# Three unread matmuls between the averaging product and the queries' product

**Profiler page.** How to read it: one execution, slowest core, us unless ns; L and a number is a source line. 1 busy time by engine, 2 the same in 40 slices (tenths; PEclk the granted TensorE clock), 3 DMA queues, 4 the chain that set the end, 5 groups by cost and what they waited for, 6 DMA issues and landing times. The chain is left out here.

```text
span 8803.7 us, 102835 instructions
## 1 busy us (share of the span) xinstructions
PE 6314.4 (72%) x30290; PEld 2534.8 (29%) x30290; DVE 6682.1 (76%) x7810; ACT 4408.5 (50%) x5988; POOL 5536.3 (63%) x2731
## 2 busy tenths in 40 slices
PE   5888888888885767667777766677776766776555
PEld 3444444444442222222222222222222222222133
DVE  3555555555555999999999999999999999999634
ACT  1222222222223766666666666666666667676400
POOL 0000000000004999999999999999999999999600
PEclk8887787787877888887788888887788888788666
DMA  1111111111113555555555555555556555555553
GB/s 30 42 38 42 36 42 38 38 43 36 38 40 115 193 195 198 187 207 185 208 183 205 186 201 194 195 199 192 201 183 210 183 204 186 203 191 197 152 151 128
DMA packets 513971, 1253.45 MB, mean 142 GB/s; under 512 B 170085, under 2 KB 172297, under 8 KB 513673
## 3 DMA queue, kind: packets, MB, share of 16 engines
q1 hardware_dynamic: 513417, 1252.41, 42.2%
q0 software_dynamic: 512, 0.53, 0.0%
HBM read 943.30 MB, written 231.21 MB: 133 GB/s over the span
## 5 line engine op out<-in xcount | busy, mean ns | idle before, releaser
L1177 DVE TENSOR_TENSOR_SCAN b_h<-b_a,b_h 128x448 f32<-128x448 f32 x3584 | 3677.3, 1074 | 294.0 <-POOL b_h L1002 148.2
L1014 POOL TENSOR_TENSOR b_h<-b_h,b_ct 128x896 f32<-128x896 f32 x1792 | 3692.1, 2090 | 24.2 <-DVE b_h L1177 16.6
L1105 ACT ACTIVATE b_a<-b_dts,decay 128x441 f32<-128x441 f32 x3584 | 2227.4, 629 | 1583.9 <-DVE b_h L1177 1564.3
L1264 PE MATMUL b_b<-b_rows,spread_b 16*128 16x512 f32 (+1 forms) x1792 | 697.9, 786 | 1487.5 <-DVE b_h L1167 1486.5
L1025 POOL MEMSET b_seq<- 128x938 f32 x2 | 1.7, 882 | 2645.9 <-POOLq L789 2645.9
L1167 DVE TENSOR_TENSOR b_h<-b_dus,b_b 128x896 f32<-128x896 f32 x1344 | 1432.9, 1066 | 73.7 <-DMA b_dus<-d_dtu 71.3
L490 DVE TENSOR_TENSOR a_xg<-a_xd,a_pb 128x784 f32<-128x784 f32 x512 | 495.3, 967 | 637.7 <-PE a_pb L604 635.5
L1272 PE MATMUL b_y<-b_h,fold 128*32 128x512 f32 (+1 forms) x7168 | 953.7, 659 | 6.8 <-POOL b_h L1014 6.8
L1002 POOL TENSOR_TENSOR b_h<-b_dus,b_bt 128x896 f32<-128x896 f32 x448 | 936.5, 2091 | 10.5 <-DMA b_dus<-d_dtu 10.5
L1264 PEld LDWEIGHTS b_b<-b_rows,spread_b 16*128 16x128 f32 x1792 | 167.4, 228 | 1756.4 <-DVE b_h L1167 1754.7
L1233 PE MATMUL b_w<-b_seq,w_conv 128*128 128x384 f32 (+1 forms) x896 | 540.5, 765 | 12.5 <-DMA b_seq<-b_seq 12.5
(11 more groups left out here) (208 smaller groups left out, 8940.3 us busy)
## 6 DMA issues: line engine op xcount, KB each, us to landing
b_bt<-d_rows SPq DMA_DIRECT2D x448, 448.0 KB, 6.0
b_ct<-d_rows SPq DMA_DIRECT2D x448, 448.0 KB, 3.6
b_dts<-d_dt SPq DMA_DIRECT2D x448, 448.0 KB, 6.0
b_dus<-d_dtu SPq DMA_DIRECT2D x448, 448.0 KB, 6.0
a_xd<-a_xn SPq DMA_DIRECT2D x256, 196.0 KB, 3.4
d_dt<-b_dt SPq DMA_DIRECT2D x112, 448.0 KB, 2.6
d_dtu<-b_soft SPq DMA_DIRECT2D x112, 448.0 KB, 2.5
b_seq<-b_seq SPq DMA_DIRECT2D x112, 234.0 KB, 3.5
```

Source lines behind the costliest of these rows:

```text
L1014: nc.gpsimd.tensor_tensor(hh[t][:], hh[t][:], ct[t // 4 % 2][:], ALU.mult).then_inc(hc_done, 1)
L1105: a(steps(bank(aa, k)), steps(half(dts[t % 4], k)), ACT.Exp, scale=decay[:, t % 4, t // 4:t // 4 + 1]).then_inc(a_done, 1)
L1177: v.tensor_tensor_scan(half(hh[t], k), bank(aa, k), half(hh[t], k), 0.0, ALU.mult, ALU.add).then_inc(h_done, 1)
L1264: last = mm(bb[:, lo:hi], spread_b[q, row, :], rows[i][q, lo:hi], start=True, stop=True)
```

**Old kernel.**

| what | value |
|---|---|
| time, median of 3 runs | 8791.29 us (8777.52 to 8808.5) |
| the profiled execution, time | 8805.53 us |
| the profiled execution, span | 8803.7 us |
| TensorE (PE) busy in the span | 6314.4 us (72%) |
| VectorE (DVE) busy in the span | 6682.1 us (76%) |
| first stage, from 120 to 2660 us: PE busy | 2103.57 of 2540 us |
| the same stretch: DVE, ScalarE (ACT) busy | 1375.28 us, 565.83 us |
| the same stretch: mean granted TensorE clock | 0.80 of full speed |

**Computes.**

```python
def _ln_c(v, eps=1e-06):
    m = jnp.mean(v, axis=1, keepdims=True)
    s = jnp.var(v, axis=1, keepdims=True)
    return (v - m) / jnp.sqrt(s + eps)
...
    # _L0_conv_ref: windows of 7 x 7, Q, K, V by 1x1 convolutions
    attn = jax.nn.softmax(jnp.einsum('nqc,nkc->nqk', Qw, Kw) * scale, axis=-1)
    ow = jnp.einsum('nqk,nkc->nqc', attn, Vw)
...
    # _L0_ffn_ref: router, two best of eight experts
    router_probs = jax.nn.softmax(x @ router_w + router_b, axis=-1)
    top_p, top_i = jax.lax.top_k(router_probs, K)
    top_p = top_p / jnp.sum(top_p, axis=-1, keepdims=True)
    expert_out = jnp.einsum('bnd,edc->bnec', x, expert_w) + expert_b
    gathered = jnp.take_along_axis(expert_out, top_i[..., None], axis=2)
...
    x = x + _L0_conv_ref(_ln_c(x), ...)
    t = _to_tokens(x)
    t = t + _L0_ffn_ref(_ln_t(t), ...)
    x = _from_tokens(t, x)
```

**Change tried.** Where a half step has both parts, three matmuls of 128 x 128 weights and 512 columns are issued between the averaging product and the wait for the queries' input. They read the centering weights and the loaded tile, and write the first bank of the other slot's pb, which nothing reads before the transposed gates of slot m are written there. They wait for nothing and signal nothing.

```diff
                                 pe.wait_ge(sq_ready[s], it + 1)
                                 strip(pb[s], average[:], sq[s]).then_inc(var_ready[s], 1)
+                                if m is not None:
+                                    for n in range(3):
+                                        mm(pb[m][:, 0:BANK], center[:], xt[s][:, 0:BANK], start=True, stop=True)
                                 pe.wait_ge(xw_ready[s], 2 * it + 2)
                                 for a, b in banks(NWA * WP):
                                     last = mm(pb[s][:, a:b], w_qk[:], xw[s][:].rearrange("p w t -> p (w t)")[:, a:b],
```

**Outcome.** New time over old: 0.9836, so faster.

The changed kernel takes 8639.07 us (median of 4 runs, 8633.41 to 8662.45) where the kernel before, run beside it, takes 8784.41 us. The ratio is 0.9836, with a 95% interval of 0.9808 to 0.9865. That is 145 us less, beyond the uncertainty, and 204 us more than the 8435 us that were forecast; it lies at the upper end of the stated range (8640 us). The profiled executions differ by as much: spans of 8803.7 and 8660.7 us.

What follows compares the result with a forecast made beforehand. The prediction saw TensorE and VectorE taking turns in the first stage, neither busy throughout. Gains of 5.75 us less 0.1 us, some 5.6 us in each of 63 half steps, make 355 us, so about 8435 us, range 8380 to 8640 us.

Steps and rivals of the forecast that it cites:

- the clock falls in TensorE's wait ahead of the queries' product: First stage, 2.97 us wait after the averaging product: clock falls from 1.00 to 0.64; work there gives back about 1.7 us.
- the three matmuls cost 0.1 us: Added matmuls ahead of the queries' product: about 3.1 us at full clock against a 2.97 us wait, 0.1 us lost.
- VectorE's routing chain ends this wait: Wait ahead of the queries' product: VectorE's routing chain ends it and isn't touched by the added matmuls.
- the clock then stays at its upper level: Behind the filled wait: queries' product gives back about 1.7 us, scores 1.8 us, wait of the probabilities' transposes 2.25 us.
- a fall in a later wait, behind the scores: Stated doubt: the clock falls behind the scores, where VectorE holds TensorE longer than now, and part of the gain is lost.
- The forecast of 5.6 us a step: Gain per first-stage half step of about 41 us: 5.75 us given back minus 0.1 us lost, some 5.6 us.
- a sum of 63 equal gains: First stage: some 5.6 us in each of 63 half steps, the first and last having no added matmuls; 355 us.
- stages two and three don't change: The two stages after the first: no change in time claimed.

**Why the prediction was wrong.**

**That the clock falls in TensorE's wait ahead of the queries' product, and that work there keeps it up: held, for most of the gain.** With the three matmuls cut to 16 columns, in the same place, the kernel took 8764.3 us beside 8795.59 us of before. With 512 columns it took 8639.07 us beside 8784.41 us. The wait fell from 2.97 to 0.40 us, and the queries' product went from 3.78 to 1.98 us, 1.80 us less where 1.7 us was forecast. This wait is not the only place that counts, though: with it left open, and one unread matmul in each of the two waits around the scores, the kernel took 8519.57 us.

**That the three matmuls cost 0.1 us: off by a little, the safe way.** In a typical half step they take 2.74 us, not 3.1, so the wait still has 0.40 us left.

**That VectorE's routing chain ends this wait: misread, without effect on a typical step.** In the kernel before, VectorE is through with the sixteen routing operations and then stands idle until ScalarE has the reciprocal standard deviations, which follow from the averaging product:

```profile
1036.37 1.04 DVE L533 TENSOR_TENSOR a_xw<-a_pa,a_sq 128x392 f32<-128x392 f32 x2 [0.83 <-ACT a_sq L434]
```

The added matmuls don't touch this chain either. But it starts with the averaging product, which takes 2.98 us at the lower level of the clock and 1.58 us at the upper; that is part of what the long half steps below lose.

**That the clock then stays at its upper level: this step failed.** It stays up through the queries' product and falls inside the scores. In a typical step the scores took 2.40 us instead of the forecast 1.88, and the products behind them ran at the lower level until soon after 1040 us. Of the 2.25 us by which the transposes of the probabilities trailed the probabilities, 2.15 us stayed. The sum for a typical step, by the rows: 1.80 us from the queries' product, 1.25 from the scores (3.65 to 2.40), 0.33 from the first gate's product (0.83 to 0.50) and 0.10 from the transposes' delay, 3.48 us in all. That is the step from 40.96 to 37.48 us, counted from one start of the queries' product to the next, where 5.6 us were forecast.

The fall needed no long wait. The longest one between the queries' product and the scores is 1.36 us, for ScalarE's copy of the gates, and about it stand seven small transposing matmuls and 64 matmuls of 49 columns. With one more unread matmul in that wait the scores ran at the upper level in every half step (2.07 us) and the kernel took 8600.89 us, so it is the open wait, and not the small matmuls of the scores, that lets the clock fall there. The prediction named a fall in a later wait, behind the scores, as its doubt, but took it for the lesser case; the fall came earlier than that. The Trainium skill, "TensorE: Matmul & The Clock Gate", section "A second HAM failure mode: psum-queue depth-cycling", tells of another kernel, of bf16 matmuls, in which TensorE's short idle times between groups of matmuls came often enough for the clock to swing between its two levels. This trace agrees: 1.00 from 1030 to 1032 us with TensorE busy for 0.64 us of the 2, then 0.84 and 0.50.

**The main cause of what was measured:** the added work moves the clock's fall from ahead of the queries' product to behind it, into the scores, which shortens most half steps to 37.48 us; the low clock behind the scores stays, and with it the 2.2 us to 35.28 us. The number that shows it: with four unread matmuls beside the three, in the waits on both sides of the scores and around the router's products, the clock is at 1.00 from 120 to 2220 us, each of 62 half steps lasts 35.28 us, and the kernel takes 8461.74 us, 0.9631 of the time before (0.9614 to 0.9648). The forecast of 5.6 us a step came out for a clock that stays up, 40.96 - 35.28 = 5.68 us, but three matmuls don't meet that condition, and the close agreement is in part luck: there the scores gave back 1.58 us and the transposes' delay 1.98 us, where 1.8 and 2.25 were forecast, and the first gate's product, which the forecast left out, made up for it with 0.33 us, with 0.1 us more from the queries' product and no 0.1 us lost.

**That all half steps behave alike, as a sum of 63 equal gains takes it: also failed.** 17 of 62 lasted over 40 us, with a second fall in the next tile's centering product or a longer one at the scores. The steps that aren't typical raise the mean from 37.48 to 38.48 us, about 62 us of the 204 us that are missing. The other part, 2.2 us in each of 62 steps, is 136 us; some 6 us are not placed. 14 of the 17 long steps come once the fall, which moves a little later from step to step, has left the scores (these took 2.64 us at 308 us, 2.24 us at 608 us and then 2.07 us at 646 us, wholly at the upper level). Why the second fall follows stays open: filling the waits around the router's products beside the change left 11 such steps and 8630.94 us.

**That stages two and three don't change: held.** The 143 us by which the spans differ are the 143 us of the half steps; from the last queries' product to the end it is 6168.8 us before and 6168.5 us after.

**What to carry to other kernels.**

Where TensorE's clock drops in a loop, look for all stretches of the period in which it does little, short waits included, before pricing the work at full clock. Here, filling the longest one moved the fall to the next, filling two shorter ones alone gave more (8519.57 us), and every step had the short length only when all of them were filled (8461.74 us). Price the full-clock period first (here 35.28 us), since it tells what is to be had, and read the clock of the changed kernel in windows as fine as the waits.

**What was not expected of the hardware.**

A wait doesn't by itself make the clock fall. In the kernel before, TensorE did nothing from 267 to 269 us at 1.00, while in 55 of 62 half steps the clock was down after that same wait. With two matmuls in the later waits and none in the long one, the clock also stayed at 1.00 from 1048 to 1050 us with TensorE idle.

The effects don't add up. One matmul in each of the two waits around the scores, alone, gave 8519.57 us; the same two together with the three of the change gave 8567.48 us, beside the same runs of before. In the latter, the clock fell in the centering product of most steps, and the three matmuls themselves took 3.83 us in one such step instead of 2.74. Why it falls there with them and seldom without them was not tested.

In a repeating loop the fall can keep its place or wander. In the kernel before, the half step repeated at 40.96 us for 55 of 62 steps with the fall in the same wait. In the kernel after, it repeated at 37.48 us for 36 of 62 with the fall in the scores, a little later each time, until it left them and long steps came. A small change can move how often each pattern occurs: three matmuls of 16 columns in the long wait gave 12 steps of about 37.5 us in place of 3, and 0.4% of the time.
